# The clearing of the first stage's semaphores begins at FFN1's entry, and the engines wait for it one slot later

**Trace summary.** The page is one execution under the profiler, slowest core; times in us unless marked ns, Lnnn a source line. Parts: engine busy times, 40 slices in busy tenths (PEclk is TensorE's granted clock), DMA queues, the critical chain, the costliest instruction groups (busy, mean ns, idle before and its releaser), DMA issues.

```text
span 595.2 us, 8985 instructions; the slowest of 8 cores (584.8 to 595.2 us)
## 1 busy us (share of the span) xinstructions
PE 497.9 (84%) x2994; PEld 325.3 (55%) x2994; DVE 411.7 (69%) x988; ACT 258.0 (43%) x591; POOL 262.7 (44%) x397
## 2 busy tenths in 40 slices
PE   4678778898868388997898699999999877799976
PEld 3567677787645155664565344444443244566654
DVE  1889798787594499867367778986777415886641
ACT  3643655553342021236667255566567752112110
POOL 3588988787542457747632000000100203755340
PEclk9777788987886799999899789999999998888875
DMA  7910000000003000000000000000000000000000
GB/s 212 268 29 2 0 2 1 3 1 0 1 2 70 1 0 2 0 1 1 0 2 1 1 2 3 1 2 2 1 3 0 2 1 0 2 18 9 17 11 18
DMA packets 8126, 10.27 MB, mean 17 GB/s; under 512 B 969, under 2 KB 7634, under 8 KB 8018
## 3 DMA queue, kind: packets, MB, share of 16 engines
q1 hardware_dynamic: 8082, 9.71, 6.3%
HBM read 8.60 MB, written 1.05 MB: 16 GB/s over the span
## 4 chain that ended last, share of the span: by engine, by line
PE 61%; DVE 19%; issue 8%; POOL 6%; ACT 5%; SPq 0%; DMA 0%; ACTq 0%; DVEq 0%; POOLq 0%
PE ffn_shared_ps L700 8%; PE att_OT_ps L2232 6%; PE ffn_gate_ps L594 5%; PE ffn_up_ps L594 5%; PE att_ST L2215 5%; PE att_MX L2182 5%; DVE att_maxes L2045 4%; PE gla_z_ps L1648 4%; PE ffn_hT_ps L672 2%; PE gla_score_ps L1590 2%; PE gla_bank L1682 2%; PE ffn_gate_ps L612 2%; POOL att_QT L1285 1%; PE ffn_up_ps L622 1%; PE ffn_p_misc L622 1%
## 5 line engine op out<-in xcount | busy, mean ns | idle before, releaser
L2045 DVE TENSOR_REDUCE att_maxes<-att_MX 128x1 f32<-128x512 f32 (+3 forms) x192 | 93.9, 550 | 20.6 <-PE att_MX L2185 14.0
L2160 ACT ACTIVATE att_PT<-att_ST 128x512 f32<-128x512 f32 (+3 forms) x192 | 83.2, 492 | 38.2 <-PE att_ST L2218 27.0
L2182 PE MATMUL att_MX<-att_KT,att_QT 128*128 128x512 bf16 (+3 forms) x192 | 61.8, 344 | 5.4 <-DVE att_maxes L2045 3.4
L2215 PE MATMUL att_ST<-att_QT,att_KT 128*128 128x512 bf16 (+3 forms) x192 | 60.6, 328 | 2.8 <-ACT att_PT L2160 2.3
L2122 POOL TENSOR_TENSOR x_all<-x_all,att_w_bo 128x256 f32<-128x256 f32 x8 | 5.8, 725 | 121.3 <-DVE x_all L2080 121.1
L700 PE MATMUL ffn_shared_ps<-wdT,ffn_hqT 128*128 128x256 f32 x192 | 57.4, 448 | 1.9 <-ACT ffn_hqT L554 1.9
L594 PE MATMUL ffn_gate_ps<-wgT,ffn_xqT 128*128 128x352 f32 x128 | 50.2, 543 | 8.9 <-SPq L55 7.8
L700 PEld LDWEIGHTS ffn_shared_ps<-wdT,ffn_hqT 128*128 128x128 f32 x192 | 40.2, 221 | 18.6 <-issue 8.8
L545 ACT ACTIVATE ffn_silu<-ffn_gate_ps 128x704 f32<-128x704 f32 x16 | 12.1, 757 | 87.4 <-PE ffn_gate_ps L594 87.4
L135 POOL TENSOR_TENSOR ffn_h<-ffn_h,ffn_hmagic 128x704 f32<-128x704 f32 x16 | 26.8, 1674 | 48.9 <-DVE ffn_hmagic L128 48.9
L594 PE MATMUL ffn_up_ps<-wuT,ffn_xqT 128*128 128x352 f32 x128 | 47.6, 498 | 0.0
(11 more groups left out here) (244 smaller groups left out, 1241.2 us busy)
## 6 DMA issues: line engine op xcount, KB each, us to landing
att_KT<-const_fills SPq DMA_DIRECT2D x1, 1024.0 KB, 10.7
att_QT<-const_fills SPq DMA_DIRECT2D x1, 1024.0 KB, 8.1
out<-x_all SPq DMA_DIRECT2D x8, 128.0 KB, 1.7
x_all<-x SPq DMA_DIRECT2D x1, 768.0 KB, 11.3
att_QT<-L_ffn_w_down SPq DMA_DIRECT2D x1, 704.0 KB, 12.4
att_QT<-L_ffn_w_gate SPq DMA_DIRECT2D x1, 640.0 KB, 7.4
att_QT<-L_ffn_w_up SPq DMA_DIRECT2D x1, 640.0 KB, 8.5
gla_mask<-const_level_masks SPq DMA_DIRECT2D x1, 448.0 KB, 13.0
```

The lines of the kernel that those rows point to most:

```text
L2045: VE.tensor_reduce(maxes[:, ph, hh, i % HALF_TILES, half:half + 1], MX[:, u % UNIT_RING, 0:unit_keys(i, half)[0]], AX.X, ALU.max).then_inc ...
L2160: A(PT[:, m % 2, hh, cs:QHALF], ST[:, (GROUP * m + hh) % SCORE_RING, cs:QHALF], ACT.Exp, scale=SCALE_B).then_inc(done["exp"], 1)
L2182: last = mm(MX[:, u % UNIT_RING, 0:keys], QT[:, PHASES[ph][0], h, at:at + P], KT[:, h, k_first:k_first + keys], start=True, stop=not masked)
L2215: last = mm(ST[:, n % SCORE_RING, cs:QHALF], KT[:, h, kt * P:(kt + 1) * P], QT[:, qh, h, cs:QHALF], start=True, stop=not diag)
```

**Old kernel.**

- time, median of 3 runs: 591.24 us (590.78 to 591.89)
- the profiled execution, its own time: 596.97 us
- its span, slowest core (core 1): 595.2 us
- spans of all 8 cores: 584.8 to 595.2 us
- busy share: TensorE, VectorE, ScalarE, GpSimd: 84%, 69%, 43%, 44%
- chain that ended last: TensorE, VectorE, issue, GpSimd, ScalarE: 61%, 19%, 8%, 6%, 5%

**Reference program.**

```python
x = x + attn_a(layernorm(x))        # gated linear attention
x = x + ffn(layernorm(x))           # FFN1
x = x + attn_b(layernorm(x))        # softmax attention, 16 heads, causal
x = x + ffn(layernorm(x))           # FFN2, the same weights

def ffn(x):                         # fp4_linear quantises both operands in blocks of 16
    h = silu(fp4_linear(x, w_gate)) * fp4_linear(x, w_up)     # 256 -> 704
    return fp4_linear(h, w_down)                              # 704 -> 256
```

**Modification.** SyncE waits for four other things before it clears. Instead of FFN1's first gate product (TensorE), `xqT` (ScalarE), the first `h` (VectorE) and the first rounding operation of `h` (GpSimd), it waits for the first transpose of x in FFN1 (TensorE), `xqT` (ScalarE), the statistics of tile 2 (VectorE, `stats` of 3) and the variance step of tile 2 (GpSimd, `var_eps` of 3). The four engines wait for `cleared` at the start of the slot of tile 2 instead of tile 1.

```diff
@@ sync
             if proj:
-                sp.wait_ge(done["gate"], 1)
+                sp.wait_ge(done["x_turned"], 1)
                 sp.wait_ge(done["xqT"], 1)
-                sp.wait_ge(done["h"], 1)
-                sp.wait_ge(done["h_shifted"], 1)
+                sp.wait_ge(done["stats"], front.READY + 1)
+                sp.wait_ge(done["var_eps"], front.READY + 1)
                 old.clear(sp)
                 sp.sem_inc(attention["cleared"], 1)
@@ vector, and in the same way gpsimd, scalar, tensor
             def slot(t, p):
-                if proj and t == 1:
+                if proj and t == 2:
                     dve.wait_ge(attention["cleared"], 1)
```

**Forecast.** SyncE's 104 serial clears, 6.5 us, were taken to bound the first FFN's entry, with the slot of tile 1 waiting for them. 591.24 - 7.6 = 583.6 us; predicted 583.7 us, range 582.7 to 585.4 us.

**Outcome.** Faster: a run takes 1.5% less time than it did.

| | before | after |
|---|---|---|
| time, median | 591.2 us (590.78 to 591.89, 4 runs) | 582.08 us (581.22 to 584.11, 4 runs) |
| ratio after / before | | 0.9849, 95% interval 0.9822 to 0.9877 |
| the profiled execution, span of its slowest core | 595.2 us | 582.3 us |
| spans of all 8 cores in it | 584.8 to 595.2 us | 577.1 to 582.3 us |

The kernel is faster by 9.1 us, 1.5%; by the interval, by 7.3 to 10.5 us.

What follows compares the result with a forecast made beforehand.

Steps and rivals of the forecast that it cites:

- main term: Entry of the first FFN: the slot of tile 1 starts about 197.7 us instead of 205.31 us, 7.6 us less.
- the first term: Whole kernel: the time before the change, 591.24 us, from which 7.6 us is subtracted.
- The order behind that is the same work, only earlier.: Behind the slot of tile 1 in the first FFN: same work, only earlier; no loss entered in the sum.
- strongest way to a slower kernel: Clears beside four busy engines five times as long, 32 us; tile 2's slot waits 9.3 us; 593 us; slower: 0.02.
- what a hand-off might lose: During the clears at the first FFN's entry: slower hand-offs lose some tenths, called more likely than the slower kernel.

**Why the prediction missed its range, though its main term held.**

**The steps that failed.** The prediction was 583.7 us, with a range of 582.7 to 585.4 us; the measured time is 582.08 us. The main cause of the faster kernel is the removed wait, 7.67 us of a core's time, and that term of the sum was right. What put the time below the range is the first term, the base of 591.24 us: measured again it is 589.07 us, 2.2 us less. A second step failed in the other direction: the work behind the wait was taken to be the same, only earlier, and gave back 0.9 us. With the base as measured again and the 6.8 us by which core 0 became shorter, the sum is 582.3 us. All nine times of the changed kernel that were compared have a median of 582.83 us, which lies in the range; that the first four came out 0.6 us below it is less than they scatter (581.22 to 584.11 us).

**What the change removed.** What is gone is the wait of all engines for the clears at the slot of tile 1. The prediction put it at 7.6 us, the distance from 205.31 us, when VectorE resumed, back to 197.7 us, when TensorE's product was ready. The step from the first to the second h product of FFN1 (VectorE's product of silu and up, with which the slot of a tile opens) fell from 14.66 to 6.99 us: 7.67. Either half of the change removed it alone: with only the wait a slot later the step was 6.98 us and the ratio 0.9890, with only the clears earlier it was 7.02 us and 0.9861.

**When the clears run.** The prediction expected them from 182.6 to 189.1 us and no engine waiting. They ran from 182.7 to 189.2 us, and the trace has no idle time that they end. Its strongest way to a slower kernel, clears made five times as long by working engines, did not come: first to last start was 6.5 us in both kernels.

**"The order behind that is the same work, only earlier."** This step failed, though it isn't what took the time out of the range. In the kernel before, GpSimd's roundings of tile 0's h and of the x behind it had run from 197.0 to 201.9 us, while VectorE stood idle in the wait. The wait gone, they run beside VectorE's chain of the next tile, and VectorE's rescaling of h starts 5.3 us into the slot where the prediction had 4.8. On core 0 of the changed kernel a scaling of 44 columns took 0.59 us instead of 0.17, ending as GpSimd's subtraction did, and a product of 704 columns 0.96 instead of 0.86, while a reduction beside the same subtraction kept its 0.88 us. That is 0.52 of the 0.64 us by which the step from the second to the third h product grew (8.09 to 8.73 us); the remaining 0.1 us came back in the step behind it (10.72 to 10.61 us). With GpSimd's roundings of that tile cut to 16 columns the scaling took 0.17 us again, and the step fell by 0.22 us and not by the whole 0.64: the normalising operation ahead of it was now held up by the next subtraction (0.71 us instead of 0.41). So the hold-up is shown for the scaling; the rest is read from the traces. TensorE's clock is no part of it on this core. Its granted clock was 1.00, the 2.4 GHz level, through the step (columns: the stretch, its length, busy time and count of TensorE's products, its weight loads, VectorE, ScalarE, GpSimd, then granted clock, DMA share, GB/s):

```profile
197.85:206.58 8.73, 5.93 (x26) 3.71 (x25) 7.77 (x21) 1.89 (x4) 6.62 (x7) 1.00 0.00 0
```

The Trainium skill, GPSIMD Engine Reference, section 1 (Specifications), says that GpSimd's SBUF interfaces are shared with VectorE, with contention for VectorE instructions in a 2-port mode or with two SBUF inputs. The Trainium skill, VectorE: DVE Perf Modes, section "Mode 2×_2P — use both read ports for one tensor", says that an f32 operation with one SBUF tensor and constants can use both read ports. The scaling is such an operation and the product reads two tensors, and they are the ones stretched, by 0.42 and 0.10 us; the trace agrees, though no row shows the ports themselves.

**A second loss.** The prediction had nothing behind FFN1. On the way from FFN1's eighth h product to the attention's first product core 0 lost 0.4 us (65.30 to 65.69 us). The last stretch of this way on core 0 of a second trace of the kernel before, in the same columns:

```profile
327.00:332.30 5.30, 2.75 (x32) 2.32 (x32) 2.73 (x5) 1.98 (x3) 0.00 (x0) 0.77 0.01 3
```

And on core 0 of the kernel after:

```profile
321.74:327.40 5.66, 3.86 (x32) 3.46 (x32) 2.59 (x5) 1.66 (x2) 0.00 (x0) 0.50 0.01 3
```

The same 32 matrix instructions take 2.75 us at a mean clock of 0.77 and 3.86 us at 0.50, the 1.2 GHz level throughout. So the work's place had moved against the stretches of low clock; this is read from the two traces, no run tested it, and it isn't the same on every core: this way took 64.8 to 66.3 us on the eight cores of the kernel before and 64.9 to 68.0 us on those of the changed one. The four terms, -7.67, +0.64, -0.11 and +0.39, make -6.75 us on core 0.

**The base, and the range.** The measured gain was 9.1 us, more than any core's trace shows. The prediction subtracted its term from 591.24 us, a median of three, as if that were the kernel's time to some tenths. Measured again, the kernel before had 589.07 us in the median of 32 runs, and the changed one 582.88 against its first 582.08. In a direct comparison the ratio was 0.9882 (0.9852 to 0.9912), 6.9 us; the medians of the cores' own times from the last copy of the first stage to the end are 403.4 and 396.5 us, again 6.9 apart. The median core of an execution had a span of 584.9 us on average in those 32 and of 577.7 us in the nine of the changed kernel, 7.2 us less. Both comparisons' intervals hold 0.987, which is what the prediction's time is to its base. So about 2 us of the 9.1 lie in the first four times of the kernel before, none below 590.78 us, a value that only seven of the 32 reach; that part of the measured gain is luck and not the change's doing. What lifted those four isn't shown; no spans of single cores are there for them. The range of 582.7 to 585.4 us was made from what a hand-off might lose. It left out that the time is that of the slowest of eight cores: the nine compared times of the changed kernel run from 581.2 to 584.4 us. In its two traces the slowest core was the one that left the first stage last, at 186.0 and 185.5 us, where the other seven left it at 180.8 to 182.1 and 179.9 to 183.1 us. That lies ahead of anything that the change touches.

**Chances.** 0.95 for faster by over 0.2% was borne out by both comparisons of the full change and by its mechanism; how far below the range the first time fell was chance.

**What to carry to other kernels.**

A wait that all engines share is priced by the step it sits in: measure from the last thing ready without it to the moment the engines resume. Then look at what the other engines did inside that wait, since their work comes to lie beside somebody's chain when it goes; here that and a shifted clock gave back about an eighth of what the removed wait was worth on the core followed. When the metric is the slowest of several cores, a median of three or four runs of the base can be off by more than the terms in dispute, and the range has to hold that.

**What the runs showed of the hardware that was not expected.**

**The clock at FFN1's entry comes in two patterns, and the early gain is given back.** The first gate product on core 0 of the changed kernel (timeline):

```profile
182.69 5.06 PE L594 MATMUL ffn_gate_ps<-wgT,ffn_xqT 128*128 128x352 f32 x8 [0.56 <-ACT ffn_xqT L560]
```

And on its core 1:

```profile
181.83 2.63 PE L594 MATMUL ffn_gate_ps<-wgT,ffn_xqT 128*128 128x352 f32 x8 [0.56 <-ACT ffn_xqT L560]
```

The granted clock was 0.50 through the one, the 1.2 GHz level, and 1.00 through the other, 2.4 GHz; the times stand as 1.92 to 1. Both forms occur with and without the change. On core 1 the first h product comes 3.1 us sooner after the first stage. But its step from tile 1 to tile 2 is 10.31 us instead of 8.73, at a mean clock of 0.83, and after the last h product of FFN2 it needs 22.87 us and not 20.12. From the last copy of the first stage to the end it took 400.0 us, 3.5 us more than core 0 with 396.5; the five other traced cores of the changed kernel with the short product took 396.1 to 396.7 us, so at best 0.4 us of the 3.1 are kept. The last stretch on core 0, in the view of stretches:

```profile
567.40:577.40 10.00, 5.23 (x23) 3.26 (x22) 1.64 (x3) 0.86 (x2) 0.00 (x0) 1.00 0.08 26
```

And on core 1:

```profile
567.50:580.30 12.80, 8.01 (x24) 5.12 (x23) 1.64 (x3) 0.86 (x2) 0.00 (x0) 0.77 0.06 20
```

With other shifts of up to 1.5 us, four of eight cores (the shortened rounding, 400.5 to 400.6 us) and five of eight (TensorE filled in its idle time, 403.9 to 404.0 us) took 4.0 and 7.5 us longer than core 0 of the changed kernel. All of the first and 6 us of the second lie behind the last h product of FFN1, far behind the edit. How the place of such stretches is set wasn't tried.

**Clearing took 63 ns a semaphore in each of three settings.** 104 clears took 6.5 us from the first to the last start when three engines stood idle, when all four worked, and when they ran 16 us later in the stage; each was recorded with 25 to 49 ns, so more than half of the 63 ns stands in no record.
